# The four finishing passes of each weight tile: GpSimd's seven tiles given to VectorE

**Trace summary.** How to read it: one execution, slowest core, us unless ns; L and a number is a source line. 1 busy time by engine, 2 the same in 40 slices (tenths; PEclk the granted TensorE clock), 3 DMA queues, 4 the chain that set the end, 5 groups by cost and what they waited for, 6 DMA issues and landing times.

```text
span 864.9 us, 9375 instructions
## 1 busy us (share of the span) xinstructions
PE 746.6 (86%) x3562; PEld 623.4 (72%) x3562; DVE 319.1 (37%) x199; ACT 238.4 (28%) x289; POOL 120.2 (14%) x77
## 2 busy tenths in 40 slices
PE   1220376967999999999999999999999999999998
PEld 1010265857998888888888888888888888888886
DVE  5888989999422222222222222222222222222200
ACT  0646566766211111111111111111111111111100
POOL 4286555555000000000000000000000000000000
PEclk9555599989999999999999999999999999999999
DMA  8220231110133333333333333333333333333211
GB/s 174 49 67 19 61 98 49 49 50 13 50 86 92 98 94 99 93 98 93 98 94 98 95 95 92 102 89 101 90 101 92 98 95 97 96 98 97 86 49 49
DMA packets 50960, 72.15 MB, mean 83 GB/s; under 512 B 5696, under 2 KB 42688, under 8 KB 50944
## 3 DMA queue, kind: packets, MB, share of 16 engines
q1 hardware_dynamic: 48640, 71.32, 29.2%
q10 hardware_dynamic: 2304, 0.62, 0.5%
HBM read 38.37 MB, written 33.55 MB: 83 GB/s over the span
## 4 chain that ended last, share of the span: by engine, by line
PE 74%; DVE 16%; ACT 4%; issue 3%; DMA 2%; DVEq 1%; ACTq 0%
PE acc L593 74%; DVE w_q L423 10%; ACT mask L497 3%; DMA y_out<-in_L_cond_lora_B_dram 2%; DVE w_raw L404 2%; DVE w_q L414 1%; DVE w_raw L402 1%; DVE x_t L326 1%; ACT value L496 0%; DVE w_lo L392 0%; DVEq L421 0%; PE p_turn L557 0%; ACTq L496 0%; DVE w_q L173 0%; DVE w_eff L180 0%
## 5 line engine op out<-in xcount | busy, mean ns | idle before, releaser
L593 PE MATMUL acc<-w_hi,x_hi 128*128 128x512 f32 (+1 forms) x1152 | 353.7, 370 | 31.2 <-DVE w_lo L392 23.5
L593 PE MATMUL acc<-w_lo,x_hi 128*128 128x512 f32 (+1 forms) x1152 | 351.7, 368 | 0.0
L593 PE MATMUL acc<-w_hi,x_lo 128*128 128x512 f32 (+1 forms) x1152 | 351.4, 368 | 0.0
L593 PEld LDWEIGHTS acc<-w_hi,x_hi 128*128 128x128 f32 x1152 | 221.2, 192 | 71.6 <-DVE w_lo L392 25.5
L593 PEld LDWEIGHTS acc<-w_lo,x_hi 128*128 128x128 f32 x1152 | 221.0, 192 | 34.9
L593 PEld LDWEIGHTS acc<-w_hi,x_lo 128*128 128x128 f32 x1152 | 220.8, 192 | 34.9
L326 DVE STREAM_TRANSPOSE x_t<-x_raw 128x2048 f32<-128x2048 f32 x32 | 73.9, 2309 | 395.1 <-DMA x_raw<-in_x_dram 394.9
L457 ACT CAST x_hi<-x_t 128x2048 fp32r<-128x2048 f32 x32 | 61.1, 1909 | 297.4 <-DVE x_t L326 297.4
L423 DVE COPY_PREDICATED w_q<-mask,value 128x1024 f32<-128x1024 uint16 x64 | 113.3, 1771 | 15.7 <-ACT value L496 6.6
L541 ACT COPY y_out<-acc 128x1024 f32<-128x1024 f32 x56 | 56.5, 1010 | 216.0 <-PE acc L593 216.0
L387 DVE TENSOR_TENSOR x_lo<-x_t,x_hi 128x2048 fp32r<-128x2048 f32 x28 | 64.2, 2292 | 63.0 <-ACT x_hi L457 63.0
(11 more groups left out here) (73 smaller groups left out, 128.5 us busy)
## 6 DMA issues: line engine op xcount, KB each, us to landing
x_raw<-in_x_dram SPq DMA_DIRECT2D x128, 256.0 KB, 5.3
out_dram<-y_out SPq DMA_DIRECT2D x56, 512.0 KB, 2.7
w_raw<-in_L_cond_weight_dram SPq DMA_DIRECT2D x8, 512.0 KB, 4.0
out_dram<-y_out SPq DMA_DIRECT2D x32, 128.0 KB, 2.0
y_out<-in_L_cond_lora_B_dram ACTq DMA_DIRECT2D x1, 256.0 KB, 14.1
a_sb<-in_L_cond_lora_A_dram ACTq DMA_DIRECT2D x1, 256.0 KB, 15.2
y_out<-in_condB_codebook_dram ACTq DMA_DIRECT2D x1, 64.0 KB, 5.6
s_log<-in_L_cond_scale_log_dram ACTq DMA_DIRECT2D x1, 32.0 KB, 7.3
```

What stands on the lines that cost most here:

```text
L593: ins = pe.matmul(dst, xs, ws, start=first, stop=last)
```

**Timings so far.**

- median of 3 runs: 866.75 us (866.23 to 867.48)
- span of the profiled execution: 864.9 us, 9375 instructions
- TensorE matmuls: 746.6 us, 86% of the span
- VectorE: 319.1 us, 37%
- ScalarE: 238.4 us, 28%
- GpSimd: 120.2 us, 14%
- DMA: 72.15 MB, mean 83 GB/s

**Computes.**

```python
lora_delta = lora_B @ lora_A * (LORA_ALPHA / LORA_RANK)        # (1024, 1024), factor 0.5
cb = codebook / clip(max(abs(codebook)), 1e-8)                 # 128 entries
scale = exp(scale_log)                                         # one for each 128 weights
normalized = (weight + lora_delta).reshape(O, I // 128, 128) / scale
thresholds = (cb[:-1] + cb[1:]) * 0.5
quantized = cb[searchsorted(thresholds, normalized, side='left')]
w = (quantized - normalized) + normalized
w_eff = (w * scale).reshape(O, I) + lora_delta
out = x + x @ w_eff.T                                          # x: (128, 64, 1024)
```

**Patch.** GpSimd keeps the constants, the scales and the four x_lo splits. VectorE calls finish_tile for every tile, right behind the last predicated copy of the tile.

```diff
             split_resident(0)
-            for t in range(OT - 1):
-                pool.wait_ge(picked, t + 1)
-                finish_tile(pool, then, t)
-                if t + 1 < RES:
-                    split_resident(t + 1)
+            for g in range(1, RES):
+                split_resident(g)
...
                 dve.wait_ge(piece_done, done(t + 1, 1))
                 dve.nop(nofuse=True).then_inc(picked, 1)
-                if t == OT - 1:
-                    dve.wait_ge(picked, OT)
-                    finish_tile(dve, then, t)
+                dve.wait_ge(picked, t + 1)
+                finish_tile(dve, then, t)
```

**Forecast.** VectorE was taken to set the pace until about 220 us. Tile 0 +5.3, tiles 1 to 3 +7.2, tiles 4 to 6 +3 and tile 7 -4.3 gave +11 us: 878 us, range 871 to 884 us.

**Outcome.** The edit cost 1.0% of the run time.

| | before | after |
|---|---|---|
| median | 867.12 us (866.23 to 867.55, 4 runs) | 876.2 us (875.03 to 876.28, 4 runs) |
| span of the profiled execution | 864.9 us | 873.2 us |

The ratio is 1.0101, with a 95% interval of 1.0089 to 1.0114: 7.7 to 9.9 us more, 9.1 by the medians.

What follows compares the result with a forecast made beforehand.

Steps and rivals of the forecast that it cites:

- VectorE sets the pace until about 220 us: Weight preparation: VectorE sets the pace until about 220 us; a shift of the last tile moves the end by as much.
- Seven tiles add 37 us: Finishing passes of seven tiles come onto VectorE's path, at tile 7's 5.3 us each, adding 37 us.
- While GpSimd works, VectorE's passes stretch: VectorE's passes beside GpSimd's work: a late tile takes 22.2 us and loses about 4.3 us to GpSimd.
- A late tile undisturbed takes 18.0 us: Late tile on VectorE, from tile 0: two 1.2 us passes, 1.5 us for the first mask, 14.0 us of copies.
- tiles 4 to 6 pay 1.0 us each: Tiles 4 to 6: each loses about 4.3 us of stretch and gets 5.3 us of finishing, +3 us together.
- the forecast sum: Net change of the whole kernel: 5.3 + 7.2 + 3 - 4.3 = +11 us.
- Tile 7 only gains, -4.3 us: Tile 7, which VectorE already finishes: no finishing is added and the stretch from GpSimd goes, -4.3 us.
- tile 0 pays 5.3 us: Tile 0, with no finishing beside it before: it gets its own finishing on VectorE, +5.3 us.
- In tiles 1 to 3, 2.5 to 3.5 us of stretch go in each: Tiles 1 to 3: x_lo split still stretches copies, finishing was partly hidden by the x_hi wait; net +2 to +3 us each.
- The way to the other side, 863 us: Copies at 1.4 us save 1.4 us in eight tiles, hidden splits 4 us: about -4; faster by over 0.2% had chance 0.08.

**Why the prediction was right, and which of its terms were mis-sized.**

The main cause: the change puts 5.2 us of finishing into VectorE's path for each of seven tiles, 36.2 us in all, and takes away 27.4 us by which GpSimd's reads of SBUF had stretched VectorE's passes. That leaves +8.8 us, and the device time rose by 9.1 us (interval 7.7 to 9.9). Both sizes come from the kernel in which neither engine finishes tiles 0 to 6, which took 842.1 us: its tiles are 5.14 to 5.20 us shorter than those of the kernel after (tile 6 apart, which lost 2.6 us to a wait for TensorE's products), and 24.9 us in sum shorter than those of before, to which these 2.6 us are added. Counted directly, from the first pass of tile 0 to the finishing of tile 7 it took 190.9 us in the trace of the kernel before and 199.6 us in that of the kernel after, 8.7 us more; the two profiled spans differ by 8.3 us, as tile 0 happened to start 0.45 us earlier in the latter.

Point by point:

- VectorE sets the pace until about 220 us, and a shift of the last tile moves the end by as much. Right: from w_lo of tile 6 to the end there are 644.6 us before and 644.5 us after.
- Seven tiles add 37 us, from the last tile's 5.3 us each. Right: 5.2 us each, 36.2 us.
- While GpSimd works, VectorE's passes stretch. Right, and the runs narrow it to GpSimd's reading: with GpSimd busy for 12 us a tile with memsets, which read nothing, a late tile took 17.5 us, as with GpSimd idle; with its five finishing passes it takes 22.2 us.
- A late tile undisturbed takes 18.0 us, so that tiles 4 to 6 pay 1.0 us each, 3 us together. Mis-sized, and this is most of the 2.5 us by which the forecast sum was too high: they pay 0.4 us each, 1.2 together. An undisturbed late tile is 17.4 to 17.5 us, because its nine copies take 13.5 us (141.16 to 154.62 in the kernel after) and not the 14.0 us that they take in tile 0 (30.96 to 44.90). Tile 0 has a longer gap between its second and third copy, which start at 32.36 and 34.31, and no later tile but the last repeats it; why stays open.
- Tile 7 only gains, -4.3 us; tile 0 pays 5.3 us. Nearly: -4.45 and +5.0 us.
- In tiles 1 to 3, 2.5 to 3.5 us of stretch go in each, +7.2 us net together. The sum was right, +6.9 together, but not evenly made: +1.5, +2.8, +2.6 us. The stretch that goes is 3.6, 2.4 and 2.5 us. More on this below the list.
- The way to the other side, 863 us, with copies at a 1.4 us pitch and the x_lo splits wholly hidden, did not come. The copies of tiles 4 to 6 came at 1.50 us each (13.5 us for nine) where tile 0's come at 1.55, and a copy beside a split still took 4.28 us in the kernel after, against 1.31 alone.

Why tile 1 gives back more than tiles 2 and 3 can be read in the trace of the kernel before. In these tiles VectorE waits, behind its first copy, for ScalarE, which rounds the next x to x_hi, and stretch that comes before this wait is partly absorbed by it. These are the copies right behind the wait and GpSimd's last finishing pass, in tile 1 and then in tile 2:

```profile
54.53 4.55 DVE L423 COPY_PREDICATED w_q<-mask,value 128x1024 f32<-128x1024 uint16 x2 [2.20 <-ACT value L496]
56.56 1.35 POOL L185 TENSOR_TENSOR w_eff<-w_eff,ident 128x128 f32<-128x128 f32 x1
```

```profile
82.27 3.40 DVE L423 COPY_PREDICATED w_q<-mask,value 128x1024 f32<-128x1024 uint16 x2 [1.39 <-ACT value L496]
83.13 1.35 POOL L185 TENSOR_TENSOR w_eff<-w_eff,ident 128x128 f32<-128x128 f32 x1
```

When the wait ended, GpSimd still had 3.4 us of finishing to do in tile 1 (54.53 to 57.91) and 2.2 us in tile 2 (82.27 to 84.48); tile 3 is like tile 2, with 2.3 us. Tiles 2 and 3 have one pass more in front of the wait, w_lo with its PSUM input, 1.2 us. This fits the 3.6, 2.4 and 2.5 us, but no run was made on it alone.

That the terms add tile by tile was shown by halves. With only tiles 4 to 6 moved the kernel took 868.76 us (+1.4), with only tiles 0 to 3 moved 874.63 us (+7.3), against 867.34 us for the kernel before beside them. Moving a tile's finishing relieves the tile after it. Moving the late tiles costs little, since each tile's 5.2 us is nearly matched by 4.7 us of stretch taken from the next; moving tiles 0 to 3 costs more, since in three of the four tiles that it relieves (1 to 3) only 2.4 to 3.6 us of stretch were on the path.

**What to carry to other kernels.**

When work moves from GpSimd to a VectorE that sets the pace, count its time on VectorE in full, and then subtract only the stretch that GpSimd's reads put on VectorE's passes where VectorE was the one waited for; find the undisturbed length in a stretch where GpSimd is idle, preferably one of the same stage. The tile whose work moves pays and the tile behind it gains, so the first and the last tile of a row come out quite unlike the middle ones. Work that only writes, as the memsets here did, can stay on GpSimd without stretching VectorE.

**What the runs showed of the hardware that was not expected.**

A copy that meets an x_lo split on GpSimd is not merely slowed. In tiles 1 to 3 of both kernels it ended 1.16 to 1.21 us behind the end of the split, whatever its start: for tile 2 of the kernel after the split ran from 86.11 to 90.61 and the copy from 87.49 to 91.77. A copy alone takes 1.31 us, so it stood for nearly the whole split. GpSimd's side is long too: the split took 5.5 to 5.7 us in tiles 1 to 3 of the kernel before, where it follows the finishing, and 4.5 to 4.6 us in the kernel after, where it starts at once behind x_hi; the copy beside it went from about 5.3 to about 4.3 us.

TensorE's granted clock in the early stage differed between the profiled executions and did not matter. From 24 to 99 us it was 0.50 (1.2 GHz) in the kernel before, with TensorE busy for 20% of that stretch, and 1.00 (2.4 GHz) in the kernel after, also at 20%. It does not go with the kernel: with only tiles 4 to 6 moved, where the work of this stretch is that of the kernel before, the clock was 1.00, and tiles 1 to 3 took 26.6, 26.7 and 26.8 us as at 0.50; with only tiles 0 to 3 moved it was 0.50, and they took what they take in the kernel after. Over 13 executions of the kernel before, the mean clock went from 0.931 to 0.985 and the time only from 866.85 to 868.14 us, with 867.64 us at 0.931. So the clock has no part in the 9.1 us.
